# A RWKV block with eight experts: expert 6's down projection and the channel value as split passes with channels on partitions

### What is the reference?

```python
xn = layernorm(x)
x = x + attn(xn) + ffn(xn)          # batch 4 x 1024 tokens x 128 channels

# attn: RWKV time mixing (a scan over time), then channel mixing
h = ln(x1)                           # x1: xn plus the time mixing
hx = shift(h)                        # the token before
xk = h * f_tmk + hx * (1 - f_tmk)
xr = h * f_tmr + hx * (1 - f_tmr)
kk = square(relu(xk @ f_kw.T))       # 512 hidden
x1 + sigmoid(xr @ f_rw) * (kk @ f_vw.T)

# ffn: 8 experts, top 2 by softmax of xn @ Wr.T
for e in range(8):
    h = gelu(xn @ W1[e].T + b1[e])   # 512 hidden
    out = out + (h @ W2[e].T + b2[e]) * w_e
```

### What was edited?

Expert 6's down projection and the channel value become three rounded passes each, with channels on the partitions and 512 tokens moving. Both need their operands split in a high and a low part (ScalarE rounds, VectorE subtracts). With channels on the partitions the router's weight of expert 6 is a row: it is stored to a DRAM buffer and read back broadcast over the partitions. The two results are mixed (`th` times the channel value, plus the weighted expert), transposed back on TensorE and added to the output. The receptance product of the channel mix (`gate_in`) is turned the same way. Several things change place: ScalarE's gelu table load, the rounding of expert 1's weight, the order of `hp`, `hm` and expert 1's gelus, the transposes of `h2` (now between the ups of experts 6 and 7), and the order at the end. Two fill matmuls are added ahead of the first transposes. The output goes out in two stores instead of four.

```diff
+        w6_hi, w6_lo, fv_hi, fv_lo = w1_hi[:, 0], w1_lo[:, 0], w1_hi[:, 1], w1_lo[:, 1]
...
+        shared = sb("shared", [P, 7, TOK])
+        difp, dif, xkp, xk, xvp, xv, xr = (shared[:, i] for i in range(7))
+        kk, w6_bc, y6, dif2 = shared[:, 0:HC], shared[:, 4], shared[:, 5], shared[:, 6]
+        kk_parts = [(w1_hi[:, 2], w1_lo[:, 2]), (w1_hi[:, 3], w1_lo[:, 3]), (x_hi[:], x_lo[:]),
+                    (g6_hi[:, 0], g6_lo[:, 0])]
...
-        LAST = [b[:, 0:P] for b in (Y[1], Y[0], A[1], A[2])]
+        LAST = [b[:, 0:P] for b in (H[0], H[1], H[2], Y[1])]
...
-            for n in range(NT):
-                sp.wait_ge(out_ready, n + 1)
-                sp.dma_start(out[:, n, :], out_sb[:, n, :]).then_inc(out_stored, 16)
-            sp.wait_ge(out_stored, 16 * NT)
+            sp.wait_ge(wT_full_sb, 1)
+            sp.dma_start(w_rows.rearrange("n e p -> (n e) p"), wT_full[:]).then_inc(w_stored, 16)
+            sp.wait_ge(w_stored, 16)
+            sp.wait_ge(h2T_ps, 1)
+            sp.dma_start(w6_bc.rearrange("p (n t) -> p n t", n=NT), w_rows[:, 6, :].partition_broadcast(P))\
+              .then_inc(w6_in, 16)
+            for i, tiles in enumerate((slice(0, NT - 1), slice(NT - 1, NT))):
+                sp.wait_ge(out_ready, i + 1)
+                sp.dma_start(out[:, tiles, :], out_sb[:, tiles, :]).then_inc(out_stored, 16)
+            sp.wait_ge(out_stored, 16 * 2)
...
+            pe.wait_ge(own_stats, 2)
+            keep_busy(2)
...
-                for n in range(NT):
-                    last = mm(tile(A[0], n), xr2[:, n * P:(n + 1) * P], mats_sb[:, FR_W:FR_W + P], start=True, stop=True)
-                last.then_inc(fr_ps, 1)
+                mm(A[0][:], mats_sb[:, FR_W:FR_W + P], xr2[:], start=True, stop=True).then_inc(fr_ps, 1)
...
+            def wide_mm(dst, w_h, w_l, a_h, a_l, m):
+                cols = slice(m * P, (m + 1) * P)
+                mm(dst, w_h[:, cols], a_h, start=(m == 0), stop=False)
+                mm(dst, w_h[:, cols], a_l, start=False, stop=False)
+                return mm(dst, w_l[:, cols], a_h, start=False, stop=(m == HC - 1))
+            def down6():
+                pe.wait_ge(w6_split, 1)
+                pe.wait_ge(y_taken, NT * 5)
+                for m in range(HC):
+                    pe.wait_ge(g6_split, m + 1)
+                    last = wide_mm(Y[0][:], w6_hi, w6_lo, g6_hi[:, m], g6_lo[:, m], m)
+                last.then_inc(y6_ps, 1)
             def channel_out():
                 pe.wait_ge(th_ready, 1)
-                pe.wait_ge(kk_ready, HC)
+                pe.wait_ge(fv_split, 1)
+                for j in range(HC):
+                    pe.wait_ge(kk_split, j + 1)
+                    last = wide_mm(A[0][:], fv_hi, fv_lo, *kk_parts[j], j)
+                last.then_inc(fv_ps, 1)
+            def turn_mixed():
+                pe.wait_ge(mixed, 1)
                 for n in range(NT):
-                    for j in range(HC):
-                        last = mm(tile(A[0], n), kk[:, j, n * P:(n + 1) * P], mats_sb[:, FV_W + j * P:FV_W + (j + 1) * P],
-                                  start=(j == 0), stop=(j == HC - 1))
-                last.then_inc(fv_ps, 1)
+                    last = nc.tensor.transpose(tile(A[1], n), th[:, n * P:(n + 1) * P], ident[:])
+                last.then_inc(mixed_ps, 1)
...
             attention_out()
             down(4)
             up(6)
+            turn_h2()
             up(7)
-            turn_h2()
             down(5)
             gate_in()
             channel_in((0, 1))
-            down(6, (0, 1))
+            down(7, (0,))
             channel_in((2, 3))
-            down(6, (2, 3))
+            down6()
             channel_out()
-            down(7)
+            down(7, (1, 2))
+            turn_mixed()
+            down(7, (3,))
...
+            nc.scalar.preload_act_table(ACT.Gelu)
             for i in range(2):
                 act.wait_ge(xT_ps, i + 1)
                 A_(x_hi[:, 2 * i * P:2 * (i + 1) * P], (A[0], Y[0])[i][:, 0:2 * P], ACT.Copy).then_inc(x_rounded, 1)
-            nc.scalar.preload_act_table(ACT.Gelu)
...
+            round_w1(1)
             gelu(0)
-            gelu(1, range(0, 1))
             act.wait_ge(zpT_ps, 1)
             A_(hp[:, 1:], A[2][:], ACT.Identity, bias=vec(LN1_B), scale=vec(LN1_W)).then_inc(hp_ready, 1)
-            gelu(1, range(1, 2))
+            gelu(1, range(0, 1))
             act.wait_ge(zmT_ps, 1)
             A_(hm[:, 1:], A[1][:], ACT.Identity, bias=vec(LN1_B), scale=vec(LN1_W)).then_inc(hm_ready, 1)
-            gelu(1, range(2, HC))
+            gelu(1, range(1, HC))
...
             A_(fk_hi[:], mats_sb[:, FK_W:], ACT.Copy).then_inc(fk_rounded, 1)
+            act.wait_ge(w2_in[6], 16)
+            A_(w6_hi, w_sb[:, 6, 1, :], ACT.Copy).then_inc(w6_rounded, 1)
+            A_(fv_hi, mats_sb[:, FV_W:FV_W + HID], ACT.Copy).then_inc(fv_rounded, 1)
             gelu(6)
-            gelu(7)
             act.wait_ge(h2T_ps, 1)
             A_(h2_halo[:], A[2][:, P - 1:P], ACT.Identity, bias=vec(LN2_B), scale=vec(LN2_W))
             A_(h2[:, 1:], A[1][:], ACT.Identity, bias=vec(LN2_B), scale=vec(LN2_W)).then_inc(h2_ready, 1)
+            gelu(7, range(0, 1))
+            for m in range(HC):
+                A_(g6_hi[:, m], g[:, 6 % G_BUFS, m, :], ACT.Copy).then_inc(g6_rounded, 1)
+                if m < HC - 1:
+                    gelu(7, range(m + 1, m + 2))
             act.wait_ge(fr_ps, 1)
             A_(th[:], A[0][:], ACT.Tanh, scale=0.5).then_inc(th_ready, 1)
-            for j in range(HC):
+            def round_kk(j):
+                act.wait_ge(kk_ready, j + 1)
+                A_(kk_parts[j][0], kk[:, j, :], ACT.Copy).then_inc(kk_rounded, 1)
+            def relu(j):
                 act.wait_ge(fk_ps, j + 1)
                 A_(kk[:, j, :], A[1 + j % 2][:], ACT.Relu).then_inc(relu_done, 1)
+            relu(0)
+            relu(1)
+            round_kk(0)
+            round_kk(1)
+            relu(2)
+            relu(3)
+            round_kk(2)
+            act.wait_ge(y6_ps, 1)
+            round_kk(3)
...
-            V.tensor_copy(w1_hi[:, 1], w_sb[:, 1, 0, :]).then_inc(w1_rounded01, 1)
-            dve.wait_ge(w1_rounded01, 2)
-            V.tensor_tensor(w1_lo[:, 1], w_sb[:, 1, 0, :], w1_hi[:, 1].bitcast(f32), ALU.subtract).then_inc(w1_split, 1)
+            split_w1(1)
...
+            dve.wait_ge(w6_rounded, 1)
+            V.tensor_tensor(w6_lo, w_sb[:, 6, 1, :], w6_hi.bitcast(f32), ALU.subtract).then_inc(w6_split, 1)
...
+            dve.wait_ge(fv_rounded, 1)
+            V.tensor_tensor(fv_lo, mats_sb[:, FV_W:FV_W + HID], fv_hi.bitcast(f32), ALU.subtract).then_inc(fv_split, 1)
...
-            take_y(5)
-            for j in range(HC):
+            def split_g6(m):
+                dve.wait_ge(g6_rounded, m + 1)
+                V.tensor_tensor(g6_lo[:, m], g[:, 6 % G_BUFS, m, :], g6_hi[:, m].bitcast(f32), ALU.subtract)\
+                 .then_inc(g6_split, 1)
+            def square(j):
                 dve.wait_ge(relu_done, j + 1)
                 V.tensor_tensor(kk[:, j, :], kk[:, j, :], kk[:, j, :], ALU.mult).then_inc(kk_ready, 1)
-            take_y(6)
+            def split_kk(j):
+                dve.wait_ge(kk_rounded, j + 1)
+                V.tensor_tensor(kk_parts[j][1], kk[:, j, :], kk_parts[j][0].bitcast(f32), ALU.subtract)\
+                 .then_inc(kk_split, 1)
+            def last_y(n):
+                dve.wait_ge(down_done, NT * (EXP - 2) + n + 1)
+                return V.scalar_tensor_tensor(out=out_sb[:, n, :], in0=LAST[n], scalar=w_tok[:, n, EXP - 1:EXP],
+                                              in1=acc[:, n, :], op0=ALU.mult, op1=ALU.add)
+            split_g6(0)
+            split_g6(1)
+            take_y(5)
+            square(0)
+            square(1)
+            split_g6(2)
+            split_g6(3)
+            split_kk(0)
+            split_kk(1)
+            square(2)
+            square(3)
+            dve.wait_ge(y_taken, NT * 6)
+            step(last_y(0))
+            dve.wait_ge(y6_ps, 1)
+            dve.wait_ge(w6_in, 16)
+            V.scalar_tensor_tensor(out=y6[:], in0=Y[0][:], scalar=2.0, in1=w6_bc, op0=ALU.mult, op1=ALU.mult)\
+             .then_inc(y6_ready, 1)
+            split_kk(2)
+            split_kk(3)
+            dve.wait_ge(y6_ready, 1)
+            dve.wait_ge(th_ready, 1)
             dve.wait_ge(fv_ps, 1)
             after(step(V.scalar_tensor_tensor(out=th[:], in0=th[:], scalar=1.0, in1=A[0][:],
                                               op0=ALU.add, op1=ALU.mult)))
-            dve.wait_ge(y_taken, NT * 7)
-            after(step(V.scalar_tensor_tensor(out=flat(acc[:]), in0=th[:], scalar=0.5, in1=flat(acc[:]),
-                                              op0=ALU.mult, op1=ALU.add)))
-            e = EXP - 1
-            for n in range(NT):
-                dve.wait_ge(down_done, NT * e + n + 1)
```

(60 more changed lines are left out.)

### What does the profiler show before the change?

How to read it: one execution, slowest core, us unless ns; L and a number is a source line. 1 busy time by engine, 2 the same in 40 slices (tenths; PEclk the granted TensorE clock), 3 DMA queues, 4 the chain that set the end, 5 groups by cost and what they waited for, 6 DMA issues and landing times.

```text
span 80.0 us, 1309 instructions; the slowest of 8 cores (78.6 to 80.0 us)
## 1 busy us (share of the span) xinstructions
PE 74.2 (93%) x464; PEld 62.0 (78%) x464; DVE 61.3 (77%) x165; ACT 44.2 (55%) x74; POOL 7.3 (9%) x26
## 2 busy tenths in 40 slices
PE   2969999969999999999999999999999799999970
PEld 1315888827898965889878999988799689999960
DVE  3199989498799899999999999985909963650940
ACT  1444997992975998894199930029990250500000
POOL 6230080000000070000000000034000000000000
PEclk9999999999999999999999999999999999999999
DMA  2999989999800000000000000000000000000021
GB/s 22 255 177 268 301 279 359 339 321 284 276 31 0 0 0 0 0 0 0 0 4 8 0 0 0 0 0 0 0 8 0 0 0 0 0 0 0 8 79 56
DMA packets 3863, 6.15 MB, mean 77 GB/s; under 512 B 560, under 2 KB 1456, under 8 KB 3856
## 3 DMA queue, kind: packets, MB, share of 16 engines
q1 hardware_dynamic: 3568, 5.90, 25.4%
q10 hardware_dynamic: 288, 0.16, 0.8%
HBM read 5.79 MB, written 0.26 MB: 76 GB/s over the span
## 4 chain that ended last, share of the span: by engine, by line
PE 72%; ACT 11%; DVE 8%; DMA 4%; issue 1%; ACTq 0%; DVEq 0%
PE ps_y L235 29%; ACT g L395 8%; PE ps_h L205 6%; PE ps_h L207 5%; PE ps_h L206 5%; PE ps_a L354 4%; DMA x_tok<-x_own 4%; PE ps_a L235 2%; PE ps_h L258 2%; PE ps_h L241 2%; PE ps_a L205 1%; PE ps_a L282 1%; PE ps_a L296 1%; PE ps_h L261 1%; PE ps_a L207 1%
## 5 line engine op out<-in xcount | busy, mean ns | idle before, releaser
L235 PEld LDWEIGHTS ps_y<-w_sb,g 128*128 128x128 f32 x240 | 28.1, 192 | 1.4 <-issue 1.0
L235 PE MATMUL ps_y<-w_sb,g 128*128 128x128 f32 x240 | 28.4, 275 | 0.0
L395 ACT ACTIVATE g<-ps_h,small_sb 128x512 f32<-128x512 f32 x32 | 21.3, 689 | 10.9 <-PE ps_h L207 10.4
L205 PE MATMUL ps_h<-x_hi,w_hi 128*128 128x512 f32 x29 | 12.1, 416 | 0.0
L207 PE MATMUL ps_h<-x_hi,w_lo 128*128 128x512 f32 x29 | 11.5, 396 | 0.0
L206 PE MATMUL ps_h<-x_lo,w_hi 128*128 128x512 f32 x29 | 11.4, 394 | 0.0
L518 DVE SCALAR_TENSOR_TENSOR acc<-ps_y,w_thrice,acc 128x128 f32<-128x128 f32 x24 | 6.7, 343 | 0.5 <-PE ps_y L235 0.5
L241 PE MATMUL ps_h<-warm 128*128 128x512 bf16 x11 | 5.3, 632 | 1.5 <-DVE warm L521 1.5
L205 PEld LDWEIGHTS ps_h<-x_hi,w_hi 128*128 128x128 f32 x29 | 5.5, 188 | 1.4 <-DVE w_lo L495 0.4
L207 PEld LDWEIGHTS ps_h<-x_hi,w_lo 128*128 128x128 f32 x29 | 5.4, 188 | 1.3
L206 PEld LDWEIGHTS ps_h<-x_lo,w_hi 128*128 128x128 f32 x29 | 5.5, 189 | 1.0
(11 more groups left out here) (180 smaller groups left out, 114.0 us busy)
## 6 DMA issues: line engine op xcount, KB each, us to landing
w_sb<-w SPq DMA_DIRECT2D x16, 256.0 KB, 7.9
mats_sb<-mats SPq DMA_DIRECT2D x1, 640.0 KB, 9.4
xp_tok<-x_pre SPq DMA_DIRECT2D x1, 256.0 KB, 5.1
out<-out_sb SPq DMA_DIRECT2D x4, 64.0 KB, 1.7
b_sb<-b SPq DMA_DIRECT2D x1, 192.0 KB, 6.2
kvr_sb<-kvr SPq DMA_DIRECT2D x1, 192.0 KB, 6.7
x_tok<-x_own ACTq DMA_DIRECT2D x1, 128.0 KB, 3.2
x_tok<-x_own SPq DMA_DIRECT2D x1, 128.0 KB, 3.0
```

The costliest lines, as they stand in the source:

```text
L205: mm(dst, w_h, a_h, start=True, stop=False)
L235: last = mm(dst, g[:, e % G_BUFS, m, n * P:(n + 1) * P], w_sb[:, e, 1, m * P:(m + 1) * P], start=(m == 0), stop=(m == HC - 1))
L395: A_(g[:, e % G_BUFS, m, :], H[i % 3][:], ACT.Gelu, bias=vec(B1 + i)).then_inc(gelu_done, 1)
```

### How fast was the old version?

| what | value |
|---|---|
| time before, median of 3 runs | 82.19 us (82.17 to 82.63) |
| profiled execution: its own time | 81.77 us |
| profiled execution: span of the slowest core | 80.0 us |
| spans of the 8 cores | 78.6 to 80.0 us |
| TensorE matmul busy | 74.2 us, 93% of the span |
| VectorE busy | 61.3 us, 77% |
| ScalarE busy | 44.2 us, 55% |
| TensorE's share of the chain that ended last | 72% |
| down projections of the experts (L235) in that chain | 29% + 2% |

### Faster or slower?

Run time went down by 1.1%.

The kernel takes 80.67 us with the change, the median of 7 runs, against 82.16 us before in the same comparison. The ratio of the two is 0.9887, with a 95% interval of 0.985 to 0.9925; it leaves out runs at a lowered granted clock and runs over 1.5% above the fastest of their kernel, so it is not the quotient of the two medians and shows less of a gain that lies in the longer runs of the kernel before. The profiled execution took 80.52 us, and its slowest core has a span of 78.7 us where it was 80.0. All eight cores now lie between 78.4 and 78.7 us; before, seven lay between 78.6 and 79.2 and one at 80.0. That one core is the core whose rows stand ahead of the prediction.

A forecast was written before the change was run, and what follows sets the result against it. The prediction took TensorE to bound the kernel nearly throughout, with VectorE close behind after 54 us. From 82.19 us it took 1.1 off for the front and added 0.4 for the tail: 81.5 us, range 80.5 to 82.6.

The forecast's parts named there:

- idle time at the h2 transposes: Between the ups of experts 6 and 7: TensorE waits about 0.9 us for normalized input, half repaid by an earlier channel mix.
- The front: First passes: fills close a 0.76 us gap, faster clock earlier, up to 0.8 us; with hp ahead of a gelu about 1.1.
- TensorE's net saving in the tail: Two f32 blocks of 3.74 us become passes of 2.8 us, saving 1.9; transposes back take 0.5; net 1.4 us.
- VectorE's lateness: In the tail: last splits of the squared channels come some 1.5 us after TensorE wants them, eating its net gain.
- The two last stores: At the end: two stores issued almost together where four were spread over 2.46 us, an estimated 0.3 us more.
- other side: Whole kernel: no earlier clock, VectorE's new work queues one more microsecond behind TensorE, 83.2 us; slower by over 1% had 0.14.

### Why the prediction held within its range and one of its steps failed

The prediction was 81.5 us, 0.7 less than before; the kernel took 80.67 us against 82.16, 1.5 less. Two things made it faster. The larger: two fill matmuls, whose result nobody reads, ahead of the first transposes bring TensorE to its higher clock level before the first passes on every core; with them taken out the kernel took 81.54 us, about 0.85 us more, and three of its eight cores ran their first passes at the lower level. The smaller: expert 6's down projection in rounded passes; with it back in plain f32 the kernel took 81.26 us, 0.55 to 0.6 us more, and the stretch from expert 6's up to the last addition (the tail) went back from 25.03 to 25.46 us, its length in the kernel before. The channel value was not put back alone. Its passes save TensorE as much as expert 6's, but with the transposes back and the idle time at the h2 transposes nothing was left of that in the kernel that had them without expert 6's.

**The front, predicted at -1.1 us: the mechanism was right, the size was read from one core.** The step was that the first passes run at 0.43 us after an idle gap, that fills close the gap, and that the clock rises earlier. It does: the first three passes of the profiled core went from 1.66 to 0.97 us, and the stretch from the first statistics to the first key matmul from 13.21 to 12.36. That is 0.85 us, not 1.1. The chain under it explains the rest: on a core whose clock is up in time that stretch was already 12.38 us, set by VectorE's statistics, GpSimd's power (1.30 us) and the normalization, and no faster TensorE shortens it. Seven of eight cores of the kernel before were such cores; on them the stretch fell by 0.02 to 0.36 us, and part of that is when data arrived (on the core with 0.36 the chain starts from a weight that landed at 6.52 us). Some 0.3 us of the 1.1 were to come from `hp` ahead of a gelu. With the two fills put alone into the kernel before, the stretch took 12.39 to 12.91 us, against 12.36 to 12.37 with the whole change, so the new order of ScalarE's and VectorE's work is worth 0.03 to about 0.2 us where data came at the same time (12.84 against 12.64 us on two cores whose first statistics began at 3.26 us). The prediction took the profiled core for all; it came out because the metric is the slowest core, and most runs of the kernel before have a core as long as that one (the counts stand below).

The lower level is seen as 0.43 us for 512 columns and the higher as 0.23. The Trainium skill's page "TensorE: Matmul & The Clock Gate", section "Wait — 56ns, not 53.3ns?", gives 426.7 ns and 215.7 ns from start to start for 512 columns at the two clocks; the trace agrees at the lower level, 0.43 us, and is a little above at the higher, 0.23.

**TensorE's net saving in the tail, predicted at 1.4 us: too large.** In the chain one block of 32 f32 records holds TensorE for 3.57 us and twelve passes for 2.76, 0.81 us each for two blocks. The prediction took 3.74 us, the time from the first start to the last end, which holds the whole of the last record; but records overlap (passes of 512 columns last 0.39 us and begin 0.23 apart), so TensorE is free earlier. Less 0.48 us for the transposes back this makes 1.14.

**VectorE's lateness, predicted at 1.5 us: this step failed.** It said that the last splits come so late that they eat the net gain. TensorE waited for them 0.21 us: the first pass on the late parts began 0.44 us after the one before it, where passes begin 0.23 us apart. The timeline of the kernel after, core 6:

```profile
71.00 0.39 PE L375 MATMUL ps_a<-w_hi,w_lo 128*128 128x512 f32 x1
71.44 0.51 PE L373 MATMUL ps_a<-x_hi,w_hi 128*128 128x512 f32 x1
71.78 0.40 PE L374 MATMUL ps_a<-x_lo,w_hi 128*128 128x512 f32 x1
```

That VectorE has no slack there was right: one more operation in its queue lengthened the tail by 0.59 us. What was wrong is the price of an operation. The prediction charged 0.70 us for each split, the duration of a record. The same timeline shows how they follow one another:

```profile
70.11 0.68 DVE L816 SCALAR_TENSOR_TENSOR shared<-ps_y,shared 128x512 f32<-128x512 f32 x1
70.71 0.68 DVE L791 TENSOR_TENSOR x_lo<-shared,x_hi 128x512 fp32r<-128x512 f32 x1
71.31 0.68 DVE L791 TENSOR_TENSOR g_lo<-shared,g_hi 128x512 fp32r<-128x512 f32 x1
```

Each lasts 0.68 us, but they start 0.60 us apart: where the next one has nothing to wait for, it starts before its predecessor has ended. From 65.63 us to the start of the last of them there are nine such intervals and one short operation, so by this estimate about 0.9 us of the 1.5 was never there. What else of the 1.5 us did not come was not taken apart. The Trainium skill's page "VectorE: DVE Perf Modes", section "Two Vector instructions with no wait between them", says that a held instruction starts only when every earlier one has finished, and that it is held when an operand starts in another group of 32 partitions than in the instructions before. The operands here all start at the first partition, and the 0.60 us between starts against 0.68 us of duration agrees with instructions that are not held.

What VectorE does cost was small and shown: with the last two splits put ahead of the weighting of expert 6, the wait went and the tail fell from 25.03 to 24.69 us. The wait of 0.21 us and the pass behind it, which took 0.34 us from start to start instead of 0.23, make 0.32 of these 0.34 us. That leaves the gain of TensorE's passes whole: 1.14 us less the net idle time at the h2 transposes (0.78 us against a wait of 0.46 for `xk2_lo` before) is 0.82, and 0.77 were measured.

**The idle time at the h2 transposes, predicted at 0.9 us, half of it repaid: right.** It was 0.78 us, and the wait of 0.46 us that stood before the channel mix is gone. The two lines, from the kernel before and the kernel after:

```profile
63.79 0.47 PE L205 MATMUL ps_a<-xk_hi,fk_hi 128*128 128x512 f32 x1 [0.46 <-DVE xk_lo L708]
```

```profile
55.55 0.76 PE L231 MATMUL ps_a<-ident,z_tok 128*128 128x128 f32 x5 [0.78 <-DVE z_tok L762]
```

With the transposes after expert 7's up again the kernel took 80.64 us and the tail 24.95: the place is worth next to nothing either way.

**The two last stores, predicted at +0.3 us: right in direction at most.** From the last addition to the end of the span the cores took 2.02 us before (median) and 2.15 after, so 0.13 us; on core 6, the slowest before, it was 2.08 and then 1.96. No run changed the stores alone.

**The sum.** The tail's terms as the prediction names them, -1.4 for TensorE, +1.5 for VectorE's lateness, half of 0.9 for the idle time and +0.3 for the stores, add up to +0.85 us, not to the +0.4 it gives; with them the forecast would have been 81.9 us. The 83.2 us of its other side does not add up either: 82.19 + 0.4 + 1.0 is 83.6 where the front gives nothing. The tail came out at 0.43 us less in place of the predicted 0.4 us more, mostly through VectorE's lateness, which was 0.3 us and not 1.5. The front gave less than forecast on the profiled core. The two misses go opposite ways, and the range of 80.5 to 82.6 us held the result near its lower end; the named 81.5 us owes part of its nearness to the slip in the sum. The other side that was named, no earlier clock and one more microsecond behind VectorE, happened in neither part.

Open: why a given core of the kernel before is late, that is, runs its first three passes in 1.66 us. The length of the gap alone does not tell. Core 6 of the profiled execution waited 0.76 us before its transposes and was late; core 3 waited 0.84 us and was not. The kernel before scatters between 80.8 and 82.5 us, and that fits the number of such cores: of 24 runs without a lowered granted clock 16 had one to three cores with a span of 80.0 us or more and took 81.76 to 82.52 us, the eight others 80.83 to 81.71; with the fills alone none of ten runs had such a core. That these cores were late in their first passes is shown only for the profiled execution; the other runs have no trace.

### What carries over to other kernels?

Before a saving is priced by the profiled core, look at the same rows on all cores, and at the spans of all runs: a term that the slowest core alone shows is worth its size only in runs that have such a core, and it may come and go between runs. Price a queue of VectorE operations by the distance of their starts where nothing is waited for, and by their duration only where each waits for the one before. When a change moves work from TensorE to VectorE, find the operation at which TensorE waits for VectorE and put what is needed there first; here that order was worth 0.34 us.

### What was not expected of the hardware?

TensorE's clock level differs from core to core in one execution of one program: in the kernels without the two fill matmuls 4 of 16 profiled cores ran their first three passes in 1.66 us, with them none of 48, which took 0.96 to 0.97. The late cores came to the first key matmul 12.91 to 13.38 us after their first statistics, 0.55 to 1.02 us later than the 12.36 us of most cores of the changed kernel. The granted clock does not show this level: on core 6 of the kernel before it reads 1.00 from 7 to 11 us, where the first passes take 0.43 us each; the durations do.

VectorE's operations over 512 columns last 0.68 us and begin 0.60 us apart where the next one has nothing to wait for; a further one lengthened the tail by 0.59 us.
